# A four-layer transformer kernel: all 32 tiles of layer 2 through the sorted expert path, and layer 3's second normalised rows kept token-major

**Trace summary.** One profiled execution on the slowest core, in us unless ns is written; L12 is line 12 of the kernel. 1 busy time (PEld: TensorE's weight loads), 2 busy tenths in 40 slices (PEclk: granted clock), 3 DMA queues, 4 the chain that ended last, 5 costly groups with the idle time before them and its releaser, 6 DMA issues. The chain is left out here.

```text
span 1146.6 us, 23809 instructions
## 1 busy us (share of the span) xinstructions
PE 1048.1 (91%) x7372; PEld 757.9 (66%) x7372; DVE 886.3 (77%) x2332; ACT 599.1 (52%) x1266; POOL 629.8 (55%) x942
## 2 busy tenths in 40 slices
PE   7999987999998889999999998999999999999664
PEld 5666565566665679857777776778975777666513
DVE  3888847899998658677788887666767888878497
ACT  3555532566554325455555553234437777667476
POOL 2555545433254745278766767863407777786310
PEclk8999988899999889999999999999999999999865
DMA  7998020000000125500000000114500000000002
GB/s 199 374 399 338 1 84 1 2 2 2 4 28 24 36 73 153 153 19 22 19 20 21 25 19 26 32 56 109 153 1 21 22 20 22 19 13 1 1 0 74
DMA packets 71555, 74.16 MB, mean 65 GB/s; under 512 B 9866, under 2 KB 57492, under 8 KB 71316
## 3 DMA queue, kind: packets, MB, share of 16 engines
q1 hardware_dynamic: 65300, 60.13, 16.4%
q0 software_dynamic: 6144, 12.64, 3.8%
HBM read 26.97 MB, written 45.78 MB: 63 GB/s over the span
## 5 line engine op out<-in xcount | busy, mean ns | idle before, releaser
L1314 DVE TENSOR_REDUCE nmax<-S 128x16 f32<-128x1024 f32 (+1 forms) x128 | 139.4, 1089 | 75.1 <-PE S L2066 49.0
L812 POOL TENSOR_TENSOR arena<-arena,zinv 128x1024 f32<-128x1024 f32 (+1 forms) x96 | 155.0, 1615 | 63.1 <-DVE zinv L1408 62.5
L2066 PEld LDWEIGHTS OX<-arena,pT 128*128 128x128 f32 x1280 | 150.2, 191 | 45.7 <-issue 45.0
L2066 PE MATMUL OX<-arena,pT 128*128 128x128 f32 x1280 | 165.0, 280 | 6.1 <-ACT pT L1009 5.7
L1009 ACT ACTIVATE pT<-PT 128x512 f32<-128x512 f32 x224 | 123.5, 596 | 53.6 <-PE PT L2167 53.0
L1374 DVE TENSOR_TENSOR arena<-S,nmax 128x1024 f32<-128x1024 f32 (+1 forms) x128 | 136.0, 1062 | 0.2 <-issue 0.2
L2167 PE MATMUL PT<-ident,arena 128*128 128x128 f32 x896 | 123.8, 279 | 7.4 <-POOL arena L812 7.2
L1023 ACT ACTIVATE arena<-arena 128x1024 f32<-128x1024 f32 (+1 forms) x128 | 120.9, 945 | 14.3 <-DVE arena L1374 13.3
L2167 PEld LDWEIGHTS PT<-ident,arena 128*128 128x128 f32 x896 | 100.7, 142 | 38.9 <-POOL arena L812 29.3
L755 POOL TENSOR_TENSOR inverse<-moments,eps 128x2 f32<-128x2 f32 (+1 forms) x111 | 21.9, 197 | 185.7 <-DVE moments L1369 132.9
L763 POOL TENSOR_TENSOR inverse<-inverse,neg_half 128x2 f32<-128x2 f32 (+1 forms) x148 | 99.1, 669 | 11.8 <-POOL inverse L755 0.2
(11 more groups left out here) (387 smaller groups left out, 2442.8 us busy)
## 6 DMA issues: line engine op xcount, KB each, us to landing
x_sorted<-q_in SPq DMA_DIRECT2D x37, 387.0 KB, 5.0
y_sorted<-q_in SPq DMA_DIRECT2D x37, 384.0 KB, 4.8
arena<-x_sorted SPq DMA_DIRECT2D x62, 129.0 KB, 2.5
y_sorted<-arena SPq DMA_DIRECT2D x62, 128.0 KB, 2.1
x<-in_x SPq DMA_DIRECT2D x4, 512.0 KB, 7.9
out<-x SPq DMA_DIRECT2D x8, 256.0 KB, 2.3
moe_flat<-y_sorted,pos POOLq DMA_INDIRECT x96, 2.6
moe_flat<-in_L_gate_up_T SPq DMA_DIRECT2D x1, 1280.0 KB, 6.4
```

Source lines behind the costliest of these rows:

```text
L812: pool.tensor_tensor(pr, pr, z, ALU.mult).then_inc(s.probs_done, 1)
L1314: dve.tensor_reduce(nmax[:, p, 0:H], S[p][:, 0:W].rearrange("p (h k) -> p h k", h=H), AX.X, ALU.max, negate=True).then_inc(s.max_done, 1)
L2066: return pe.matmul(out, lhsT, rhs, start=start, stop=stop)
```

**Old kernel.**

| | before |
|---|---|
| median of 3 runs, us | 1149.65 (1148.14 to 1150.38) |
| profiled execution, its time / its span, us | 1148.79 / 1146.6 |
| mean granted PE clock | 0.953 |
| PE busy | 1048.1 us, 91% |
| DVE busy | 886.3 us, 77% |
| POOL busy | 629.8 us, 55% |
| ACT busy | 599.1 us, 52% |
| DMA packets, moved | 71555, 74.16 MB |

**Task.**

```python
x = x + tanh(g_xattn[2]) * xattn2(layernorm(x), ctx)
# layer 2 FFN: 8 routed experts, the best 2 of each token, and 2 shared ones
scores = softmax(xt @ gate_w.T)
_, idx = top_k(scores + gate_bias, 2)
for e in range(8):
    gate_e = sum(where(idx == e, weights, 0.0), axis=1)
    y = y + gate_e[:, None] * ((silu(xt @ w1[e].T) * (xt @ w3[e].T)) @ w2[e].T)
z = silu(xt @ sw1.T) * (xt @ sw3.T) @ sw2.T          # every token
x = x + tanh(g_ffn[2]) * (y + z)
x = x + tanh(g_xattn[3]) * xattn3(layernorm(x) * gamma + beta, ctx, mask)
# layer 3 FFN: quantised to integers by the largest |x| of all tokens
xq = clip(round(x / scale), -128, 127) * scale
h = fake_quant(silu(xq @ Wg.T) * (xq @ Wu.T));  x = x + tanh(g_ffn[3]) * (h @ Wd.T)
```

**Change tried.** Layer 2 now has 32 sparse tiles: 39 slots instead of 31, and 32 tiles scattered and gathered. The dense steps left to it are the two shared experts, 12 steps in the first part (groups 0 to 5) and 4 in the last (groups 7 and 6). The routing of the last 8 tiles is ranked inside the first part. In attention 2 POOL issues the scatters of one block of 8 tiles in four steps of four DMAs instead of eight steps of two; the blocks 2 and 3 come after that attention, 32 DMAs. Layer 3's attention takes the gathered rows with a lead of 8 tiles, and adds them from its first tile on. Its second-normalised tiles are written to `xnT` token-major, with no transpose and no copy; the FFN scales and clamps them there, PE turns each group, and ACT takes the integers from the turned bank.

```diff
-SPARSE = 24
+SPARSE = {1: 24, 2: 32}
-SLOTS = 2 * SPARSE * P // SLOT + EXPERTS - 1
+SLOTS = {l: 2 * SPARSE[l] * P // SLOT + EXPERTS - 1 for l in (1, 2)}
+LATE_RANK, LATE_COUNTS = 4, (5, 6, 7)
+GATHER_LEAD, ADD_LEAD, ADDED_AT = {2: 2, 3: 8}, {2: -1, 3: 5}, {2: RG, 3: 0}
+SHARED_ORDER = (0, 1, 2, 3, 4, 5, 7, 6)
-    groups = [...] if l == 1 else [(g, (8, 9)) for g in range(6)] + [(6, range(10)), (7, range(10))]
+    groups = [...] if l == 1 else [(g, (8, 9)) for g in SHARED_ORDER]
...
 # POOL, behind attention 2
-            pending = [(1, v) for v in range(LAST - SCATTER_FROM[2] - 8, 8)] + [(2, v) for v in range(8)]
-            for g in range(2, 8):
+            for g in range(2, 6):
+                scatter(2, 2, 2 * (g - 2))
                 pool.wait_ge(s.gu_done, k0[2] + 2 * (g - 1))
                 split_tokens(2, g)
-                if g < 6:
-                    scatter(2, *pending[g - 2])
-            for k, v in pending[4:]:
-                scatter(2, k, v)
+                scatter(2, 2, 2 * (g - 2) + 1)
+            for v in range(8):
+                scatter(2, 3, v)
+            pool.wait_ge(s.gu_done, k0[2] + 12)
+            split_tokens(2, 7)
             slots(2)
+            pool.wait_ge(s.slot_gu, SLOTS0[2] + SLOTS[2])
+            split_tokens(2, 6)
+            last_rows_stored(2)
+            for n in range(OPENING[0] + GATHER_LEAD[3]):
+                gather_first(2, n)
+                gather_second(2, n)
...
 # DVE, between the shared steps of the first part
+            def late_routing(stage):
+                if stage == 0:
+                    for i in range(2, 5):
+                        position(2, 2, i)
+                for at in LATE_ROUTING[stage]:
+                    routing2(3, at)
...
 # layer 3, attention: written token-major, not turned
+                    if a.l == 3:
+                        return xnT[:, n * P:n * P + P]
-                    if is_tile(t - 3):
+                    if is_tile(t - 3) and a.l != 3:
                         pe.transpose(OX[:, P:2 * P], src, ident[:, :]).then_inc(s.xT2_done, 1)
...
 # layer 3, FFN
+            def turn3(g):
+                if g < 2:
+                    pe.wait_ge(s.x01_clamped, g + 1)
+                else:
+                    pe.wait_ge(s.xq_clamped, g - 1)
+                    pe.wait_ge(s.xq_made, g - 1)
+                for q in range(4):
+                    n = 4 * g + q
+                    ins = pe.transpose(turned3[g % 2][:, P * q:P * q + P], xnT[:, P * n:P * n + P], ident[:, :])
+                ins.then_inc(s.xT2_done, 1)
+            turn3(0)
+            turn3(1)
+            for g in range(GROUPS):
                 gate_up3(g)
+                if g + 2 < GROUPS:
+                    turn3(g + 2)
-                act.activation(xq[:, ds(g, 1), :]..., xnT[:, ds(g * BANK, BANK)], ACT.Identity, bias=neg_magic[:, :])
+                act.activation(xq[:, g, :], turned3[g % 2], ACT.Identity, bias=neg_magic[:, :])
```

More of the change, by code:

```diff
@@ L74 @@
 OPENING = (-5, -4, -3)
-OPENING_EXPERT = {1: {4: -5, 5: -4, 6: -3}, 2: {4: -5, 6: -4, 8: -3}}
-FOLD_EXPERT = {0: 0, 2: 1, 4: 2, 6: 3}
-BIAS_EXPERT = 3
-SPARSE = 24
+OPENING_BEHIND = {1: {0: -5, 1: -4, 2: -3}, 2: {1: -5, 2: -4, 3: -3}}
+FOLD_BEHIND = {1: {0: 0, 2: 1, 4: 2, 6: 3}, 2: {0: 0, 1: 1, 2: 2, 3: 3}}
+BIAS_BEHIND = 3
 RG = 8
+ROTATED = 24
+SPARSE = {1: 24, 2: 32}
+SPARSE0 = {1: 0, 2: 24}
+RANKED = {1: 3, 2: 4}
+RANKED0 = {1: 0, 2: 3}
 SLOT = 2 * P
-CAP = SPARSE * P + SLOT
-SLOTS = 2 * SPARSE * P // SLOT + EXPERTS - 1
+CAP = SPARSE[2] * P + SLOT
+SLOTS = {l: 2 * SPARSE[l] * P // SLOT + EXPERTS - 1 for l in (1, 2)}
+SLOTS0 = {1: 0, 2: SLOTS[1]}
+SLOT_TABLE = 40
 ROW = D + 1
@@ L95 @@
 RANK_PHASE = {1: 5, 2: 6}
-SORTED = EXPERTS * CAP + (EXPERTS - 1) * SLOT
-FILL_X, FILL_Y, FILLS = 774, 768, 37
+SORTED = 288 * P
+FILL_X, FILL_Y, FILLS = 1032, 1024, 36
+assert SORTED >= EXPERTS * CAP + (EXPERTS - 1) * SLOT
 assert P * FILLS * FILL_X == SORTED * ROW and P * FILLS * FILL_Y == SORTED * D
 DenseStep = namedtuple("DenseStep", "k g e half opens closes a")
+SHARED_ORDER = (0, 1, 2, 3, 4, 5, 7, 6)
 def dense_steps(l):
-    groups = [(6, range(8)), (7, range(8))] if l == 1 else [(g, (8, 9)) for g in range(6)] + [(6, range(10)), (7, range(10))]
+    groups = [(6, range(8)), (7, range(8))] if l == 1 else [(g, (8, 9)) for g in SHARED_ORDER]
     k, a, out = (0, 0, []) if l == 1 else (16, 16, [])
@@ L118, in part @@
 def part(l, last):
-    return [d for d in DENSE[l] if (d.g == GROUPS - 1 and (l == 2 or d.e >= 4)) == last]
+    return [d for d in DENSE[l] if (d.g == 7 and d.e >= 4 if l == 1 else d.g >= 6) == last]
 def before(l, d):
@@ L468, in flamingo_program, with rows_of @@
         base_row = sb("base_row", [1, RG, 8])
-        slot_row = sb("slot_row", [8, 32])
+        slot_row = sb("slot_row", [8, SLOT_TABLE])
         picked_bf = sb("picked_bf", [P, RG, 8], BF16)
[L471 to L478, removed]
+        seen = sb("seen", [P, 5, 8], BF16)
+        w_second = sb("w_second", [P, 4, RG])
+        slots_of = sb("slots_of", [8, 3, SLOT_TABLE])
+        slots_bf = sb("slots_bf", [8, SLOT_TABLE], BF16)
+        slot_f = sb("slot_f", [1, 4, SLOT_TABLE])
+        slot_expert = sb("slot_expert", [1, SLOT_TABLE], I32)
+        slot_start = sb("slot_start", [1, SLOT_TABLE], I32)
+        pos = {1: sb("pos1", [P, 2, SPARSE[1]], I32), 2: sb("pos2", [P, 2, SPARSE[2]], I32)}
         rk = rb[:, 16:24, :]
-        moe1_wide = sb("moe1", [P, SPARSE * ROW])
+        moe1_wide = sb("moe1", [P, 24 * ROW])
         moe1 = moe1_wide[:, 0:3 * 8 * P].rearrange("p (a e n) -> p a e n", a=3, e=8)
-        token_rows = {1: xnT_wide[:, 0:SPARSE * ROW].rearrange("p (t c) -> p t c", c=ROW),
-                2: moe1_wide[:, :].rearrange("p (t c) -> p t c", c=ROW)}
         moe2_flat = sb("moe2_flat", [P, 4864])
+        token_rows = {1: [xnT_wide[:, 0:24 * ROW].rearrange("p (t c) -> p t c", c=ROW)],
+                      2: [moe1_wide[:, :].rearrange("p (t c) -> p t c", c=ROW), moe2_flat[:, 0:RG * ROW].rearrange("p (t c) -> p t c", c=ROW)]}
+        def rows_of(l, n, count=1):
+            part = token_rows[l][n // 24]
+            return part[:, n % 24:n % 24 + count, :]
         moe2_in = moe2_flat[:, 0:3840].rearrange("p (a e n) -> p a e n", a=3, e=10)
@@ L642, in load_rows @@
             def load_rows(l, j):
-                J = SLOTS * (l - 1) + j
+                J = SLOTS0[l] + j
                 load(xs[:, J % X_RING, :, :], sorted_rows(x_sorted, load_at, j), s.rows_loaded[J % X_RING])
             def slots(l):
-                sp.wait_ge(s.scattered1, 16 * SPARSE * l)
-                sp.wait_ge(s.scattered2, 16 * SPARSE * l)
+                sp.wait_ge(s.scattered1, 16 * (SPARSE0[l] + SPARSE[l]))
+                sp.wait_ge(s.scattered2, 16 * (SPARSE0[l] + SPARSE[l]))
                 sp.wait_ge(s.slots_step, 10 * l)
-                done(sp, s.slot_y, SLOTS * (l - 1) - 1)
+                done(sp, s.slot_y, SLOTS0[l] - 1)
                 for j in range(X_RING):
                     load_rows(l, j)
-                for j in range(SLOTS):
-                    J = SLOTS * (l - 1) + j
+                for j in range(SLOTS[l]):
+                    J = SLOTS0[l] + j
                     sp.wait_ge(s.slot_y, J + 1)
                     sp.dma_start(sorted_rows(y_sorted, store_at, j), ys[:, J % Y_RING, :, :]).then_inc(s.y_stored[J % Y_RING], 16)
-                    if j + X_RING < SLOTS:
+                    if j + X_RING < SLOTS[l]:
                         load_rows(l, j + X_RING)
@@ L739, in last_rows_stored @@
             def last_rows_stored(l):
-                for J in range(SLOTS * l - Y_RING, SLOTS * l):
+                for J in range(SLOTS0[l] + SLOTS[l] - Y_RING, SLOTS0[l] + SLOTS[l]):
                     pool.wait_ge(s.y_stored[J % Y_RING], 16 * (J // Y_RING + 1))
@@ L800, in step @@
                     if a.l in (2, 3):
[L801 to L806, removed]
+                        if a.l == 2 and t == -2:
+                            last_rows_stored(1)
+                        if 0 <= t + GATHER_LEAD[a.l] < SPARSE[a.l - 1]:
+                            gather_first(a.l - 1, t + GATHER_LEAD[a.l])
+                    if a.l == 1 and t >= SCATTER_FROM[1]:
+                        scatter(1, (t - SCATTER_FROM[1]) // 8, (t - SCATTER_FROM[1]) % 8, (0,))
+                    late = (t - SCATTER_FROM[2]) % 8 if a.l == 2 and t >= SCATTER_FROM[2] else 8
+                    if late < 4:
+                        scatter(2, (t - SCATTER_FROM[2]) // 8, 2 * late)
                     n = t + 1
@@ L817, in step @@
                     if a.l in (2, 3):
-                        if 0 <= t + 2 < SPARSE:
-                            gather_second(a.l - 1, t + 2)
+                        if 0 <= t + GATHER_LEAD[a.l] < SPARSE[a.l - 1]:
+                            gather_second(a.l - 1, t + GATHER_LEAD[a.l])
                     if a.l == 1 and t in (32, 35):
                         split_tokens(1, 6 + t // 35)
```

(101 more changed lines are left out.)

161 lines of the change are left out of this document (64 added, 97 removed), and 5 rows, old and new, of the table LATE_ROUTING.

**Predicted.** PE was taken to bound the kernel through layer 2's FFN and layer 3's attention, DVE layer 3's FFN. Terms +2 + 11 - 11 - 4 + 1 + 4 = +3 us gave 1152.7 us; predicted 1152.5 us, range 1143 to 1160.

**Effect.** Run time went up by 2.2%.

| | before | after |
|---|---|---|
| median, us | 1150.02 (1148.14 to 1150.38) | 1172.45 (1171.49 to 1176.88) |
| after / before, 95% interval | | 1.0218 (1.0191 to 1.0245) |
| profiled execution, span, us | 1146.6 | 1171.1 |
| mean granted PE clock | 0.953 | 0.937 |
| PE busy, us | 1048.1 | 1034.0 |

What follows compares the result with a forecast made beforehand.

Steps and rivals of the forecast that it cites:

- Attention 2 has POOL denser, +1 us: In attention 2, POOL's denser work, with the scatters packed four a step, was to add 1 us.
- gives nothing: Layer 2's FFN, first part: eight dense steps fewer save nothing; slots wait for POOL's scatters, starting effectively at 786 against 784, +2 us.
- The forecast's count of the queue: Behind attention 2: POOL's 32 scatters about 41 us, two waits 6 us, four splits of 2 us, from 720 to about 776 us.
- The slots, forecast +11 us: Layer 2's FFN: eight more slots, one every 1.38 us, add 11 us.
- forecast -11 us for six dense steps fewer: Layer 2's FFN, last part: six dense steps fewer, -14 us, of which first gathers before attention 3's opening take back about 3.
- forecast -4 us in the attention and +4 us in the FFN: Layer 3: attention sheds transposes, -3 us, and drain, -1; FFN transposes between matmuls add 1 at start, 0.5 for each of seven groups.
- The strongest way to the other side: POOL's scatters end ten us earlier, block 2 starting within attention 2's drain; PE's wait and slow clock shrink: 1142 us.

Runs made afterwards that it cites:

- the one with the scatters spread: The changed kernel with attention 2's scatters issued as in the kernel before, two DMAs a step from step 21 to 35, one pair behind the attention: 1164.4 us, 1.0121.
- the one without the front gathers: The changed kernel with the first 8 tiles' gathers for attention 3 replaced by zeros and POOL's wait for stored rows put to the ninth tile: 1166.46 us.

**Why the prediction was wrong.**

The outcome was 1172.45 us against a forecast of 1152.5 us with a range up to 1160. The main cause of the slowdown is POOL's queue of indirect DMAs, the scatters that bring the tokens' rows into the sorted table: four a step inside attention 2 in place of two, and 16 more of them in all, before the slots may begin. With the four-a-step order alone, and all else as before, the kernel took 1167.38 us against 1150.12 (+17.3). With that order taken back from the changed kernel it took 1164.4 us (-8.0 against 1172.45, still 14.3 above the kernel before), and with the last block's 16 scatters left out as well 1142.14 us (-22.3 more, one run). The two do not add up, since the slots wait for the end of one queue: scatters that are not packed into the attention are issued behind it, in front of the same slots.

- The step that failed: "Attention 2 has POOL denser, +1 us". The stretch grew by 17.8 us, and with the issue order alone put back it fell to its old length, 221.9 us from the first scaling of probabilities to the FFN against 221.8. The numbers for it were in the trace before: a scatter holds POOL for 1.27 us, so two more a step are 2.5 us more, on an engine that is busy there for 7.2 to 8.7 of 10 us and idle for 1.57 us in a step of 7.0 us. The step measured took 9.1 us. I judged by one stretch of that trace, from 645 to 655 us, in which POOL issued two gathers and three scatters and PE was still at 10.0 of 10 us. But that is no room for four scatters a step, step after step, and of POOL's pace in the drain, where each tile's probabilities, deviations and scatters are links of one chain, I made no estimate. With the burst of the first block alone the kernel lost 5.9 us; the 11 us that remain of the 17.3 are by difference the drain's. Within a burst POOL also stands idle until its own last scatter has landed, 0.9 us in the steady part and 0.5 us in the drain, where two a step had left it no such wait, and everything behind it waits along.
- The first part of layer 2's FFN "gives nothing": right. It took 65.5 us from first gate matmul to first slot against 65.0, although ten dense steps had left it. PE stood idle for 18.7 us before the slots' first transposes and its clock fell to 0.50 there. The forecast's count of the queue held too: 32 scatters with their waits and splits, 55 us from 720 to about 776 us; they took 54.6 us. What it had wrong was their start, 736.6 us, behind the late attention, so that the last ended at 791.1 us.
- The slots, forecast +11 us: 13.4 us. Eight slots at 1.38 us are 11.0; the remaining 2.4 us are for the most part the first slots at the low clock, 0.51 from 800 to 805 us: in a kernel otherwise the same up to there, whose clock was back at 1.00 by then, the slots took 2.1 us less. The forecast had put the low clock into its first part and not here.
- The last part of layer 2's FFN with the opening steps of attention 3, forecast -11 us for six dense steps fewer: -5.0 us to attention 3's first scores (24.4 against 29.4) and -3.3 us to its first scaling of probabilities. This term was mis-sized by 6 to 8 us. With the first eight tiles' gathers left out 4.0 us of it came back; the rest is put down to the opening steps' chain through DVE, POOL and PE, which does not shorten when dense steps leave. The chain is in the trace; no run took it alone.
- Layer 3, forecast -4 us in the attention and +4 us in the FFN: with this part alone the kernel took 1145.96 us against 1150.12, ratio 0.9967. The attention's share was right for the part alone (-2.3 us from first to last scaling and -1.8 us behind it), but in the changed kernel it is -0.4 and -2.2 us. The FFN's was not: +0.4 us with the part alone and +1.1 us in the changed kernel. I had put PE's transposes on DVE's path for each of seven groups; PE is busy for 33.79 of 61 us there, so they found room in its idle time.
- The strongest way to the other side, the queue ending ten us earlier and 1142 us, named the right quantity and the wrong sign: when POOL's scatters end decided the time, and they ended 15 us later than assumed. The rival that was not named is that the new order would delay the attention which it runs beside.

**What to carry to other kernels.**

Before work is packed into fewer steps of a pipeline, add it to what the engine already does in one step and compare the sum with the step's period: an engine that is 80% busy is more than full with two more operations of 1.27 us in a step of 7.0 us, and everything behind them in its queue comes late. Nor is it enough to spread such work out again: what is not issued inside the stage is issued behind it (8.0 us came back here, of 22.4). Removing work from PE is worth nothing in front of a wait that another engine's queue ends; follow that queue to its last element and add its landing and the first load. In the drain of a pipeline there is no neighbouring tile to cover a delay, so an issue that can wait should stand behind the operations on which the next stage depends.

**What the runs showed of the hardware.**

A small DVE operation with two inputs in SBUF stretched while POOL's large multiplication ran. On DVE's timeline of the changed kernel this one took 2.56 us, where others of the same shape and form take 0.22 us:

```profile
714.93 2.56 DVE L1501 TENSOR_TENSOR rb<-rb,rev 128x64 f32<-128x64 f32 x1
...
722.33 0.22 DVE L1513 TENSOR_TENSOR rb<-rb,rev 128x64 f32<-128x64 f32 x1
```

POOL's scaling of the probabilities, 128x1024 with two inputs, ran from 715.49 to 717.40 us, and the DVE operation ended right behind it, at 717.49 us. In the kernel before, too, three such operations took 1.0 to 1.5 us in the drain, and each ended within 0.1 us of the end of an element-wise operation on POOL. The Trainium skill, "GPSIMD Engine Reference", section 1, "Specifications", says that POOL's SBUF interfaces are shared with VectorE, with contention for DVE instructions that have two SBUF inputs; by that rule, this trace agrees. No run here took this cost by itself.

The scatter's two durations are to be kept apart. It holds POOL for 0.96 us and the gap of 0.30 us, and its data is there 2.3 us after its start in the chain. The Trainium skill, "Perfetto Trace Analysis", "DMA Instruction — SWDGE (GPSIMD)", says that the profiled end of such an instruction is the end of the descriptors' making and not of the data's moving; the two durations in this case's chains agree with it. What the queue costs is the first of them, and what the slots wait for behind the last scatter is the second.

PE's clock fell to 0.50 in the changed kernel, in the one with the scatters spread and in the one without the last block's, in each at PE's wait before the slots, also where the wait was short: with the last block's scatters left out PE was busy for 1.09 of the 5 us from 760 us on, and the five us behind them ran at 0.50. When the clock comes back differs from one execution to the next: behind idle times of 18.7 and 18.4 us the first slots ran at 0.51 in the changed kernel and at 1.00 in the one without the front gathers, for 2.1 us of difference.
